# Inverse spectral stage: two quarters per step, and a first layer x transform on four 64x64 tiles

### What does this kernel compute?

```python
def _spectral_conv(h, w1, w2):
    xf = jnp.fft.rfft2(h)
    top = jnp.einsum('bixy,ioxy->boxy', xf[:, :, :M1, :M2], w1)
    bot = jnp.einsum('bixy,ioxy->boxy', xf[:, :, -M1:, :M2], w2)
    of = jnp.zeros(xf.shape, dtype=xf.dtype)
    of = of.at[:, :, :M1, :M2].set(top)
    of = of.at[:, :, -M1:, :M2].set(bot)
    return jnp.fft.irfft2(of, s=(h.shape[-2], h.shape[-1]))
h = jnp.einsum('bhwi,ic->bhwc', x, fc0_w) + fc0_b
h = h.transpose(0, 3, 1, 2)
for l in range(LAYERS):
    sc = _spectral_conv(h, w1r[l] + 1j * w1i[l], w2r[l] + 1j * w2i[l])
    pw = jnp.einsum('bihw,oi->bohw', h, pw_w[l]) + pw_b[l][None, :, None, None]
    y = sc + pw
    mean = y.mean(axis=(0, 2, 3), keepdims=True)
    var = y.var(axis=(0, 2, 3), keepdims=True)
    y = (y - mean) * jax.lax.rsqrt(var + EPS)
    y = y * gamma[l][None, :, None, None] + beta[l][None, :, None, None]
    h = jax.nn.gelu(y, approximate=False)
```

### What does the change do?

The inverse stage does its work in steps of two quarters. On TensorE a step is both transposes, one y transform, both pointwise products and both x transforms, in this order. ScalarE and VectorE also group two quarters. The lags shrink by one to two quarters. In the first layer the x transform uses four tiles of 64x64, with twice the matmuls; in the later ones it stays on two row tiles. The first layer's zeroing covers both pixel buffers exactly, and its mixed spectra are loaded ahead of the wait for it.

```diff
@@ inv_loads (sync engine) @@
-                if first:
-                    sp.wait_ge(S["z_zero"], 1)
...
                 load_mixed(At(0, 0, 0, 0))
+                if first:
+                    sp.wait_ge(S["z_zero"], 1)
+                    for q in range(2):
+                        load_pixels(l, first, At(0, 0, q, 0))
...
-                    a = At(t, u, q, 0)
+                    a = At(t, u, q, -2)
...
-                    b = At(t, u, q, 8)
+                    b = At(t, u, q, 6)
...
-                    if a.ok and (first or a.s >= 2):
+                    if a.ok:
                         if a.pair >= 2:
-                            sp.wait_ge(S["pY"], l * 128 + (a.pair - 2) * 8 + q // 2 * 4 + 4)
+                            sp.wait_ge(S["pY"], l * 128 + (a.pair - 2) * 8 + a.q // 2 * 4 + 4)
@@ inv (TensorE); the bodies of transpose, inverse_y and pointwise are those of before @@
+                def inverse_x(a):
+                    pe.wait_ge(S["eT3"], l * 64 + a.s + 1)
+
+                    for j in range(4):
+                        for w in range(2 if first else 1):
+                            n = 64 if first else 128
+                            for x in range(2):
+                                o, c = slice(x * 64, x * 64 + 64), j * 128 + w * 64
+                                last = nc.tensor.matmul(P[4 + 2 * (a.q % 2) + x][w * 64:w * 64 + n, j * 128:j * 128 + 128], ATs[o, a.q % 2, c:c + n], i2c[o, x * 128:x * 128 + 128], start=False, stop=j == 3)
+                                if j == 3 and w * 64 + n == 128:
+                                    last.then_inc(S["pY"], 1)
+
                 def step(t, u, q):
-                    a = At(t, u, q, 5)
...
-                    a = At(t, u, q, 1)
...
-                    a = At(t, u, q, 6)
...
+                    if q % 2 == 0:
+                        a, b, n = At(t, u, q, 4), At(t, u, q + 1, 4), At(t, u, q, 0)
+                        if a.ok:
+                            transpose(a)
+                            transpose(b)
+                        if n.ok:
+                            inverse_y(n)
+                        if a.ok:
+                            pointwise(a)
+                            pointwise(b)
+                            inverse_x(a)
+                            inverse_x(b)
@@ inv (ScalarE); pixels is the GELU of one quarter, result its two copies out of PSUM @@
-                    c = At(t, u, q, 4)
...
-                    a = At(t, u, q, 6)
...
+                    if q % 2 == 0:
+                        a, c = At(t, u, q, 4), At(t, u, q, 2)
+                        if c.ok and not first:
+                            pixels(c)
+                            pixels(At(t, u, q + 1, 2))
+                        if a.ok:
+                            result(a)
+                            result(At(t, u, q + 1, 4))
@@ inv (VectorE) @@
-                    nc.vector.memset(part(32768 + 6144, 8192), 0.0).then_inc(S["z_zero"], 1)
+                    nc.vector.memset(part(32768 + 8192, 8192), 0.0).then_inc(S["z_zero"], 1)
...
+                    if q % 2 == 0:
+                        for lag, part_of in ((4, transposed), (0, inverse), (6, moments)):
+                            for e in range(2):
+                                a = At(t, u, q + e, lag)
+                                if a.ok:
+                                    part_of(a)
```

More of the change, by code:

```diff
@@ L464, in inv @@
                 pw = wc6 if first else wbd
-                def step(t, u, q):
-                    a = At(t, u, q, 5)
[L468 to L474, removed]
-                    a = At(t, u, q, 1)
[L476 to L487, removed]
-                    a = At(t, u, q, 6)
[L489 to L507, removed]
@@ new lines, in transpose, with inverse_y @@
+                def transpose(a):
+                    wait(pe, "eI1", l * 64 + a.pair * 4 + 4)
+                    wait(pe, "eT3", l * 64 + a.s - 1)
+                    for i in range(4):
+                        j = 4 * a.q + i
+                        last = tr(P[2 + a.q % 2][:, i * 128:i * 128 + 128], Ai[a.par][:, j * 128:j * 128 + 128])
+                    last.then_inc(S["pT3"], 1)
+                def inverse_y(a):
+                    if a.q == 0:
+                        pe.wait_ge(gl[a.par], l * 256 + a.t * 32 + 32)
+                    wait(pe, "eI1", l * 64 + a.s)
+                    for m in range(8):
+                        for w in range(2):
+                            image, half = image_half(l, a.q // 2, w)
+                            for v in range(2):
+                                o, x, k = slice(v * 64, v * 64 + 64), image * 512 + m * 64, v * 128 + half * 64
+                                last = nc.tensor.matmul(P[v][w * 64:w * 64 + 64, m * 64:m * 64 + 64], Gt[a.par][o, x:x + 64], i1c[o, k:k + 64], start=True, stop=True)
+                    last.then_inc(S["pI1"], 1)
@@ new lines, in pointwise @@
+                def pointwise(a):
+                    if first:
+                        pe.wait_ge(zl[a.par][a.q // 2 * 2], a.t * 32 + 32)
+                        pe.wait_ge(zl[a.par][a.q // 2 * 2 + 1], a.t * 32 + 32)
+                    else:
+                        pe.wait_ge(S["z_gelu_c"], (l - 1) * 64 + a.pair * 4 + a.q // 2 * 2 + 2)
+                    wait(pe, "eY", l * 128 + a.s * 2 - 2)
+                    for w in range(2):
+                        for x in range(2):
+                            o, n = slice(x * 64, x * 64 + 64), w * 2048 + a.q * 512
+                            nc.tensor.matmul(P[4 + 2 * (a.q % 2) + x][w * 64:w * 64 + 64, :], pw[o, o], zbuf[a.par][o, n:n + 512], start=True, stop=False)
@@ L626, in inv, with pixels, result @@
                 enter(act, "act", 2 * l + 2)
-                def step(t, u, q):
-                    c = At(t, u, q, 4)
[L630 to L633, removed]
-                    a = At(t, u, q, 6)
[L635 to L643, removed]
+                def pixels(c):
+                    z = zbuf[c.par][:, QCOL[c.q] * 1024:QCOL[c.q] * 1024 + 1024]
+                    wait(act, zl[c.par][c.q], 256 + (l - 1) * 128 + c.t * 16 + 16)
+                    nc.scalar.activation(z, z, ACT.Gelu, bias=bbi, scale=bsc).then_inc(S["z_gelu_c"], 1)
+                def result(a):
+                    for h in range(2):
+                        act.wait_ge(S["pY"], l * 128 + a.s * 2 + h + 1)
+                        if h == 0 and a.pair >= 1:
+                            if a.q % 2 == 0:
+                                act.wait_ge(yst[a.q // 2], (l * 16 + a.pair) * 32)
+                            act.wait_ge(S["eS"], l * 128 + a.s * 2 - 6)
+                        nc.scalar.activation(ychunk(a, h), P[4 + 2 * (a.q % 2) + h][:, :], ACT.Identity, bias=bias0 if first else pwb_c).then_inc(S["eY"], 1)
+                def step(t, u, q):
+                    if q % 2 == 0:
[6 more added lines that the diff above has]
+                            result(At(t, u, q + 1, 4))
                 if first:
@@ new lines, in transposed, with inverse @@
+                def transposed(a):
+                    dve.wait_ge(S["pT3"], l * 64 + a.s + 1)
+                    wait(dve, "pY", l * 128 + a.s * 2 - 2)
+                    nc.vector.tensor_copy(ATs[:, a.q % 2, :], P[2 + a.q % 2][:, :]).then_inc(S["eT3"], 1)
+                def inverse(a):
+                    v, b = a.q % 2, a.q // 2
+                    dve.wait_ge(S["pI1"], l * 32 + a.pair * 2 + b + 1)
+                    nc.vector.tensor_copy(Ai[a.par].rearrange("p (y h z k) -> p h y z k", h=2, z=2, k=2 * KX)[:, b, :, :, v * KX:v * KX + KX],
+                                          P[v][:, :].rearrange("p (k y z) -> p y z k", k=KX, z=2)).then_inc(S["eI1"], 1)
@@ new lines, in moments @@
+                def moments(a):
+                    dve.wait_ge(S["eY"], l * 128 + a.s * 2 + 2)
+                    for h in range(2):
+                        so = stats.rearrange("p (t c) -> p t c", c=96)[:, a.t, a.par * 48 + (a.q * 2 + h) * 6:a.par * 48 + (a.q * 2 + h) * 6 + 6]
+                        nc.vector.bn_stats(so, ychunk(a, h)).then_inc(S["eS"], 1)
+                def step(t, u, q):
+                    if q % 2 == 0:
[4 more added lines that the diff above has]
+                                    part_of(a)
```

### What does the profiler show before the change?

The page is one execution under the profiler, slowest core; times in us unless marked ns, Lnnn a source line. Parts: engine busy times, 40 slices in busy tenths (PEclk is TensorE's granted clock), DMA queues, the critical chain, the costliest instruction groups (busy, mean ns, idle before and its releaser), DMA issues. The chain is left out here.

```text
span 2660.8 us, 78068 instructions
## 1 busy us (share of the span) xinstructions
PE 2291.4 (86%) x33963; PEld 1473.0 (55%) x33963; DVE 1673.8 (63%) x2610; ACT 1651.8 (62%) x2581; POOL 139.9 (5%) x126
## 2 busy tenths in 40 slices
PE   7679989967997998699989959996996999954999
PEld 4556657755664776566557656663222666642444
DVE  4767878884776787577778766773003676644443
ACT  2823458875776887677678785776996455412333
POOL 0000000000000000000000000000000111102443
PEclk9989989998998999899989989998998698866999
DMA  5746577658998774799977478997551000012332
GB/s 175 239 146 219 212 276 261 200 195 265 369 347 289 270 259 140 249 353 356 357 245 258 167 226 302 365 342 260 178 177 45 1 2 2 2 27 64 89 88 61
DMA packets 179185, 537.41 MB, mean 202 GB/s; under 512 B 23263, under 2 KB 38335, under 8 KB 178623
## 3 DMA queue, kind: packets, MB, share of 16 engines
q1 hardware_dynamic: 178847, 532.42, 59.4%
HBM read 362.61 MB, written 170.37 MB: 200 GB/s over the span
## 5 line engine op out<-in xcount | busy, mean ns | idle before, releaser
L398 PE MATMUL P<-cst,mem 128*128 128x128 f32 (+1 forms) x3760 | 529.2, 285 | 52.8 <-DMA mem<-in_x 14.3
L643 ACT ACTIVATE mem<-P,small 128x512 f32<-128x512 f32 x512 | 323.5, 684 | 364.1 <-PE P L505 283.9
L398 PEld LDWEIGHTS P<-cst,mem 128*128 128x128 f32 (+1 forms) x3760 | 412.6, 144 | 172.7 <-issue 122.2
L505 PEld LDWEIGHTS P<-cst,mem 64*128 64x128 f32 x4096 | 251.4, 188 | 213.1 <-DVE mem L774 109.2
L786 DVE BATCH_NORM_STATS2 mem<-mem 128x6 f32<-128x512 f32 x512 | 327.0, 681 | 45.9 <-ACT mem L643 45.5
L816 DVE COPY mem<-P 128x512 f32<-128x512 f32 x384 | 247.8, 686 | 99.3 <-PE P L398 98.0
L505 PE MATMUL P<-cst,mem 64*128 64x128 f32 x4096 | 301.2, 286 | 1.4 <-issue 1.4
L779 DVE COPY mem<-P 128x512 f32<-128x512 f32 x256 | 174.9, 686 | 142.6 <-PE P L486 142.6
L633 ACT ACTIVATE mem<-mem,small 128x1024 f32<-128x1024 f32 x192 | 237.9, 1239 | 37.7 <-DMA mem<-z_d 37.7
L774 DVE COPY mem<-P 128x512 f32<-128x512 f32 x256 | 176.6, 690 | 112.3 <-PE P L398 111.9
L661 ACT ACTIVATE mem<-mem,small 128x1024 f32<-128x1024 f32 x192 | 232.6, 1248 | 7.4 <-DMA mem<-z_d 6.3
(11 more groups left out here) (169 smaller groups left out, 2994.5 us busy)
## 6 DMA issues: line engine op xcount, KB each, us to landing
mem<-z_d SPq DMA_DIRECT2D x384, 512.0 KB, 5.3
z_d<-mem SPq DMA_DIRECT2D x256, 512.0 KB, 6.7
mem<-in_wmix SPq DMA_DIRECT2D x64, 1024.0 KB, 8.5
G_d<-mem SPq DMA_DIRECT2D x128, 256.0 KB, 3.9
mem<-G_d SPq DMA_DIRECT2D x128, 256.0 KB, 5.8
hz<-z_d SPq DMA_DIRECT2D x64, 512.0 KB, 4.7
mdB<-dT_d SPq DMA_DIRECT2D x44, 384.0 KB, 5.6
mem<-in_x SPq DMA_DIRECT2D x128, 12.0 KB
```

Source lines behind the costliest of these rows:

```text
L398: return nc.tensor.matmul(out, in_, ident[0:n, 0:n], start=True, stop=True, is_transpose=True)
L505: last = nc.tensor.matmul(banks[x][:, j * 128:j * 128 + 128], ATs[o, a.q % 2, j * 128:j * 128 + 128], i2c[o, x * 128:x * 128 + 128], start ...
L643: nc.scalar.activation(ychunk(a, h), P[4 + 2 * (a.q % 2) + h][:, :], ACT.Identity, bias=bias0 if first else pwb_c).then_inc(S["eY"], 1)
```

### How fast was the old version?

| quantity | before |
| --- | --- |
| median of 3 runs | 2651.93 us (2640.61 to 2654.14) |
| the profiled execution | 2662.93 us, span 2660.8 us |
| TensorE matmul busy | 2291.4 us (86%) |
| VectorE busy | 1673.8 us (63%) |
| ScalarE busy | 1651.8 us (62%) |
| share of 16 DMA engines, main queue | 59.4%, 532.42 MB |
| x transform, line 505 | 301.2 us busy, x4096, 286 ns each |
| result copies, line 643 | 323.5 us busy, x512, 684 ns each |
| pixel activations, line 633 | 237.9 us busy, x192, 1239 ns each |
| moments, line 786 | 327.0 us busy, x512, 681 ns each |

### What was expected?

TensorE was taken to bound the first layer's inverse stage, transfers the three later ones. From 2652 us, 22 came off for fewer switches and 3 for the shorter pipeline: about 2627 us, range 2606 to 2648.

### Did it help?

Change in run time: -1.6%.

The changed kernel takes 2609.14 us (median of 4 runs, 2600.51 to 2613.66), against 2652.01 us before (4 runs). The ratio is 0.9838, with a 95% interval of 0.9801 to 0.9875: 42.9 us less, or 1.6%. The span of the profiled execution went from 2660.8 to 2610.2 us.

A forecast was written before the change was run, and what follows sets the result against it.

The forecast's parts named there:

- TensorE sets the first stage: First layer's inverse stage: 0.12 to 0.24 us per switch saved, four saved, say 0.7 us per two quarters, 22 us.
- VectorE is the next limit: First layer's inverse stage: VectorE needs 5.05 us per two quarters, below the 5.6 us expected.
- The later stages are bound by transfers: Three later inverse stages: transfers take 6.6 us per two quarters, over TensorE's 6.33; TensorE's 0.4 us saving becomes waiting.
- The doubled matmuls of the first layer have no price: First layer's x transform: doubled matmuls are half as tall and run side by side, so no time was added.
- The way to the other side: ScalarE activates two quarters before evacuating results: 0.4 us per two quarters over 96, 38 us, near 2668 us; slower 0.08.
- A shorter pipeline brings 1 us per stage: Later inverse stages: the shorter pipeline was allowed 1 us per stage, 3 us in all.

### Why was the prediction right on the first layer and short on the others?

The time was forecast at 2627 us, within 2606 to 2648, and came out at 2609.14. The main cause of the 42.9 us is that TensorE does two quarters in 5.58 us instead of 6.33 in the first inverse stage, and in 5.82 instead of 6.33 at the shortest in the three later ones, because its array is divided anew less often. The first stage took 194.1 us for 213.4 before; with both orders put back it took 200.4 us, and with row tiles put back in it 198.9. With both the order of TensorE and that of VectorE put back, a later stage took 222.5 us, for 216.8 as changed and 224.6 before, so the orders brought 5.7 of the 7.9 us there. The time fell within the range because the first stage came out as worked out; for the later ones its sum had 3 us where 23.6 were measured.

- **TensorE sets the first stage, and switches between whole array, row tiles and four tiles are what it loses time on.** Right. Six switches became two there and the period fell by 0.75 us, 0.19 us per switch, where 0.12 to 0.24 had been estimated and 0.7 us in all. With the first layer's x transform put back on row tiles (three switches) the period was 5.82 us; with the orders of TensorE and VectorE put back (four switches) it was 5.90 us. The stage became 19.2 us shorter, for 22 forecast, as some pairs of quarters still took 5.9 to 6.4 us. The same pointwise product lasts 0.86 us ahead of work on the same division and 0.97 ahead of work on another. The Trainium skill states that changing the tiling mode "drains the TensorE" (TensorEngine Tiling (Array Packing), Key Properties); the trace agrees, by these 0.11 us.
- **VectorE is the next limit but isn't reached.** Right in the changed kernel: it is busy for 0.87 of the first stage. But it is close enough that its order matters: with TensorE's order alone put back, the copy that TensorE waited for stood behind four moments, the period rose to 6.64 us, and the kernel took 2660.7 us, more than before the change.
- **The later stages are bound by transfers, so TensorE's saving brings nothing there and they gain 3 us together.** Wrong, and this is the step that failed: they gained 23.6 us (8.2, 6.1 and 9.3). The prediction took the rate in the stretch where the DMA share was 1.00 (358 GB/s, 6.6 us per two quarters) for the pace of the whole stage. In the middle of the stage it was that: over quarters 17 to 56 of the 64, two quarters took 6.64 us before and 6.56 after, though TensorE alone needed 6.33 and then 5.84. But of the 7.9 us that a stage gained, only 1.7 came there; 3.7 came in the first sixteen quarters and 2.5 behind quarter 56. In the first 20 us of such a stage the DMA share was 0.68. With half of each pixel load left out, the kernel before took 213.9 us per later stage instead of 224.6, and the changed kernel 198.5 instead of 216.8. So transfers had added 10.7 us to what TensorE asks for, and add 18.2 now: 7.5 of TensorE's 15.4 us were lost to them, and the middle alone lost 8.1. Why the last quarters gain more with all loads (2.5 us) than with halved ones (0.3) stays open.
- **The doubled matmuls of the first layer have no price.** Right where they are: the first stage gains 4.8 us by them. In the later stages they would have one: with four tiles in every layer each later stage took 38 us more and the kernel 2717.6 us. The trace shows TensorE stopping after 125 or 126 matmuls in the middle of groups, which fits a want of instructions; no run isolated that.
- **The way to the other side, ScalarE's two activations holding up the results.** It didn't come as a loss. Between 650 and 800 us ScalarE's waits for no engine, ahead of the result copies, came to 17.2 us after the change (4 waits, the longest 4.9 us) and 21.6 us before it (10 waits, the longest 2.8 us). They are fewer and longer, but the DMA share stayed at 1.01 to 1.02, so the queue was not thinned.
- **A shorter pipeline brings 1 us per stage.** Not refuted: with the two orders put back and lags and loads as changed, the eighth quarter's results of a later stage were out 2.4 us earlier than before. The stages took 222.5 us on average, for 224.6 before, and these 2.1 us are within the scatter of single stages.

### What carries over to other kernels?

Where TensorE alternates between divisions of its array, group the work by division over two units of the pipeline, and group the engine that feeds it in the same way: here six switches made two saved 0.75 us of 6.33, and grouping VectorE and ScalarE without TensorE lost all. A DMA share of 1.00 in a stretch tells of that stretch and not of the whole stage. Read the share and the pace for the start, the middle and the end before you write off a saving: here the middle, 40 of 64 quarters, gave 1.7 us and the two ends 6.2. Halving the transfers shows what TensorE alone would ask for. And before splitting matmuls into more and smaller ones in a stretch with saturated DMA, count the instructions: the profile lists their queue among those of the DMA engines.

### What did the runs show of the hardware?

- TensorE seems to run short of instructions when the DMA engines are saturated; this is read from the trace and not isolated. Instructions came 256 to a packet. With 152 matmuls per pair of quarters it ran freely at a DMA share of 0.66 (period 5.58 us), and in a stretch of a later stage stopped after 125 and then 126 matmuls, at a share of 0.94 to 0.98, for up to 4.0 us. The rate of the data's transfers fell too, to about 299 GB/s.
- A switch between divisions cost 0.19 us on average in the first stage (0.75 us over four) and 0.17 in the later ones (0.51 us over three), at a granted clock of 1.00. By group of work, these 0.51 us are 0.15 of the transposes, 0.17 of the pointwise products and 0.20 of the x transforms. The averages hide a difference of shape: two x transforms with one switch behind them took 1.99 us on row tiles and 1.86 on four tiles. Whether four tiles are faster by themselves or only cheaper to leave was not separated.
- The part behind the last aggregation, the same code in every kernel here, took 842.0 us before, 838.7 as changed, and between 824.6 and 841.6 us in the experiments. In two of these executions the granted clock in its attention part was 0.76 at 838.7 us and 0.81 at 826.2 us, over windows at the same place. A difference of 10 us between two single executions of this kernel says little by itself; the stages' own durations say more.
